# A reordered head: w_in pieces, packed codes and scales in another order, unit 0's keys and values first

**Profile.** The page is one execution under the profiler, slowest core; times in us unless marked ns, Lnnn a source line. Parts: engine busy times, 40 slices in busy tenths (PEclk is TensorE's granted clock), DMA queues, the critical chain, the costliest instruction groups (busy, mean ns, idle before and its releaser), DMA issues.

```text
span 183.6 us, 3181 instructions; the slowest of 8 cores (182.1 to 184.4 us)
## 1 busy us (share of the span) xinstructions
PE 174.0 (95%) x1348; PEld 138.2 (75%) x1348; DVE 134.8 (73%) x185; ACT 86.2 (47%) x105; POOL 7.9 (4%) x18
## 2 busy tenths in 40 slices
PE   7998889998988899999999999999999999999994
PEld 2776668874467897878878787787878878787762
DVE  3447479999797999999999889598787953613113
ACT  3126797434034963756727725553561574111200
POOL 0510002000000100100001001000100000000000
PEclk9999999999999999999999999999999999999999
DMA  5868999991001353623803700800520000000003
GB/s 109 260 187 257 320 336 320 245 224 41 0 4 57 86 118 78 138 44 86 175 0 108 152 0 0 175 0 2 123 52 0 0 4 0 0 4 0 0 0 114
DMA packets 4831, 17.53 MB, mean 95 GB/s; under 512 B 693, under 2 KB 972, under 8 KB 4690
## 3 DMA queue, kind: packets, MB, share of 16 engines
q1 hardware_dynamic: 3456, 11.01, 20.1%
q0 software_dynamic: 1216, 6.33, 16.0%
q10 hardware_dynamic: 146, 0.00, 0.0%
HBM read 10.62 MB, written 0.52 MB: 61 GB/s over the span
## 4 chain that ended last, share of the span: by engine, by line
PE 72%; DVE 11%; DMA 7%; issue 4%; ACT 2%; SPq 2%; POOL 1%; POOLq 0%; DVEq 0%
PE ps L544 43%; PE ps L569 23%; DMA packed_sb<-packed 7%; PE ps L523 4%; PE ps L457 1%; POOL early L268 1%; DVE parts_sb L744 1%; ACT w L299 1%; SPq L227 1%; DVE codes L700 1%; DVE region L807 1%; DVE region L824 1%; DVE x2T L879 1%; DVE region L819 1%; DVE region L829 1%
## 5 line engine op out<-in xcount | busy, mean ns | idle before, releaser
L544 PE MATMUL ps<-x2T,w 128*128 128x256 f16 (+1 forms) x480 | 43.8, 251 | 1.6 <-ACT x2T L364 1.4
L544 PE MATMUL ps<-x2T,early 128*128 128x256 f16 x384 | 43.2, 273 | 0.0
L544 PEld LDWEIGHTS ps<-x2T,w 128*128 128x128 f16 x480 | 38.9, 98 | 5.6 <-ACT x2T L364 1.8
L544 PEld LDWEIGHTS ps<-x2T,early 128*128 128x128 f16 x384 | 37.6, 98 | 4.3
L886 DVE SCALAR_TENSOR_TENSOR region<-region,undo,ps 128x512 f32<-128x512 f32 x16 | 11.9, 745 | 23.2 <-PE ps L544 23.2
L382 ACT ACTIVATE region<-region 128x512 f16<-128x512 f32 x16 | 10.1, 631 | 34.6 <-DVE region L886 34.6
L299 ACT ACTIVATE w<-codes 128x2048 f16<-128x2048 fp8e4 x12 | 22.8, 1900 | 4.1 <-DVE codes L700 4.1
L299 ACT ACTIVATE early<-codes 128x2048 f16<-128x2048 fp8e4 x12 | 22.7, 1896 | 0.0
L569 PE MATMUL ps<-w,region 128*128 128x256 f16 (+1 forms) x144 | 22.1, 308 | 0.0
L569 PE MATMUL ps<-early,region 128*128 128x256 f16 (+1 forms) x144 | 21.8, 308 | 0.0
L480 PE MATMUL ps<-early 128*128 128x256 f32 x80 | 18.9, 382 | 2.3 <-DMA early<-w_in 2.3
(11 more groups left out here) (117 smaller groups left out, 128.4 us busy)
## 6 DMA issues: line engine op xcount, KB each, us to landing
scl<-parts_sb POOLq DMA_DIRECT2D x8, 768.0 KB, 5.5
early<-w_in SPq DMA_DIRECT2D x10, 512.0 KB, 11.5
packed_sb<-packed SPq DMA_DIRECT2D x8, 384.0 KB, 5.0
w_out_sb<-w_out SPq DMA_DIRECT2D x1, 1024.0 KB, 11.9
region<-all_scales SPq DMA_DIRECT2D x1, 768.0 KB, 7.3
early<-p_rows SPq DMA_DIRECT2D x1, 256.0 KB, 3.0
out<-h SPq DMA_DIRECT2D x1, 256.0 KB, 2.1
out<-h SPq DMA_DIRECT2D x2, 128.0 KB, 1.9
```

The lines of the kernel that those rows point to most:

```text
L544: last = nc.tensor.matmul(ps[:, GATE_BANK + 2 * b + m, i * TOK + first:i * TOK + first + count], w[:, ws, m, 1 - kt // 2, at:at + P], x2T[ ...
```

**Old kernel.**

| what | value |
|---|---|
| median of 3 runs (185.74 to 208.44) | 185.77 us |
| the profiled execution's own time | 186.93 us |
| spans of its cores | 182.1 to 184.4 us |
| span of the core that the page shows | 183.6 us |
| TensorE busy, that core | 174.0 us (95%) |
| VectorE busy | 134.8 us (73%) |
| ScalarE busy | 86.2 us (47%) |
| chain of waits: TensorE's share | 72% |
| chain of waits: VectorE's share | 11% |
| chain of waits: DMA's share | 7% |

**Task.**

```python
h = E[ids] @ P.T                                  # 512 features
q, k, v, a, g = split(layernorm(h) @ w_in.T, 5)   # 16 heads of 32
q = q * rsqrt(mean(q * q) + eps);  k = tanh(k)
a = clip(sigmoid(a + 2), 0.6, 0.9995)
# per chunk of 64: prefix = cumprod(a); states = prefix * (state + cumsum(k * v / max(prefix, 1e-6)))
y = sigmoid(g) * (q * memory) + (1 - sigmoid(g)) * v
h = h + y @ w_out.T
x = layernorm(h)
# three 4096 x 512 weights (gate, up, down): 4-bit codes times a scale for each 32
h = h + (gelu(x @ Wg.T) * (x @ Wu.T)) @ Wd.T
```

**Patch.** The order of the ten pieces changes: unit 0's keys and values come ahead of unit 1's decay. Four `w_in` pieces are issued ahead of the gathers, and the packed codes of group 0 behind them; the scales move behind five pieces, `w_out` behind all ten, the codes of group 1 behind eight. The scales get a buffer shared with `h` and `xn2` in place of one shared with the values. The mean of P is one matmul on a VectorE sum. On VectorE unit 0's prefix, key-value product and scan run before the scales are split, and the shift and magnitudes of group 1 move behind the gating. On ScalarE and TensorE the lists are reordered to suit, with fewer warming matmuls; `x2_high(1)` runs before `convert(1, 0)`, and the first gate products start after both tiles' projections.

```diff
-PIECES = [(0, Q), (1, Q), (0, A), (1, A), (0, K), (0, V), (1, K), (1, V), (0, G), (1, G)]
+PIECES = [(0, Q), (1, Q), (0, A), (0, K), (0, V), (1, A), (1, K), (1, V), (0, G), (1, G)]
-WARM_FIRST, WARM_SECOND = 4, 3
+WARM_FIRST, WARM_SECOND = 4, 1
...
+        scales_sb = late[:, 0:MATS * GW].rearrange("p (m w) -> p m w", m=MATS)
...
# SyncE
             sp.dma_start(flat(p_sb), p_rows).then_inc(p_in, 16)
             load_w_in(0)
+            load_w_in(1)
+            load_w_in(2)
+            load_w_in(3)
+            sp.wait_ge(gathers_issued, 1)
             load_packed(0)
-            load_w_in(1)
-            sp.wait_ge(gathers_issued, 1)
-            load_w_in(2)
+            load_w_in(4)
             sp.dma_start(flat(scales_sb), all_scales).then_inc(scales_in, 16)
-            load_w_in(3)
-            load_w_in(4)
+            load_w_in(5)
+            load_w_in(6)
+            load_w_in(7)
+            load_packed(1)
+            load_w_in(8)
+            load_w_in(9)
             sp.dma_start(flat(w_out_sb), w_out).then_inc(w_out_in, 16)
-            load_packed(1)
-            for j in range(5, N_PIECES):
-                load_w_in(j)
...
# ScalarE
+            copy_wc(3)
+            square_q(0)
+            square_q(1)
             convert(0, 0)
-            copy_wc(2)
-            square_q(0)
-            convert(0, 1)
             root_q(0)
...
             key(0)
             value(0)
+            scale_scales()
+            copy_wc(6)
+            decay(1)
...
             root_second(0)
             x2_high(0)
-            copy_h(0)
             root_second(1)
+            nc.scalar.activation(warm[:, 3:4], bias[:, 0:1], ACT.Gelu_apprx_tanh)
+            x2_high(1)
             convert(1, 0)
-            x2_high(1)
+            convert(1, 1)
+            copy_h(0)
             copy_h(1)
...
# TensorE
             fold(0)
+            make_gram()
+            fold(1)
+            fold(2)
             turn_emb(0)
             turn_emb(1)
             make_z(0)
             make_z(1)
-            fold(1)
+            fold(3)
             turn_embs(0)
             turn_embs(1)
-            fold(2)
             make_q(0)
-            fold(3)
             make_q(1)
             fold(4)
...
             project(0, 0)
+            project(1, 0)
             open_sum(1)
-            project(1, 0).then_inc(attn_made, 1)
             project(0, 1)
-            project(1, 1).then_inc(attn_made, 1)
             turn_x2(0)
+            project(1, 1)
+            open_gates(0)
+            turn_x2(1)
+            open_gates(1)
...
# VectorE
-            norm_q(0)
-            shift_low(1)
-            invert_q(1)
+            invert_q(1)
+            scale_factors()
+            norm_q(0)
             norm_q(1)
+            prefix(0)
+            key_value(0)
+            weigh_key_value(0)
+            scan_memory(0)
             scales_high()
             scales_low()
             undo_factors()
-            prefix(0)
             prefix(1)
-            key_value(0)
-            weigh_key_value(0)
-            scan_memory(0)
-            magnitudes(1)
+            query_memory(0)
             key_value(1)
             weigh_key_value(1)
             scan_memory(1)
...
             x2_low(0)
+            shift_low(1)
+            scale_low(0, 1)
             second_stats(1)
             second_variance(1)
-            scale_low(0, 1)
+            magnitudes(1)
             second_norm(1)
             join_signs(1)
```

More of the change, by code:

```diff
@@ L98, in sem @@
             return ctx.enter_context(nc.semaphore(name))
-        h = sb("h", [P, TT, D], F32)
+        late = sb("late", [P, 2 * TT * D], F32)
+        h = late[:, 0:TT * D].rearrange("p (t d) -> p t d", t=TT)
+        xn2 = late[:, TT * D:2 * TT * D].rearrange("p (t d) -> p t d", t=TT)
+        scales_sb = late[:, 0:MATS * GW].rearrange("p (m w) -> p m w", m=MATS)
         x2T = sb("x2T", [P, 2, KT, TOK], F16)
-        xn2 = sb("xn2", [P, TT, D], F32)
         packed_sb = sb("packed_sb", [P, PACKED_SLOTS + 1, MATS * WORDS], U8)
@@ L150, in lm_layer @@
         mean = sb("mean", [P, P], F32)
+        p_sum = sb("p_sum", [P, P], F32)
         last_row = sb("last_row", [1, P], F32)
@@ L181, in lm_layer @@
         last_spread, last_copied, gathers_issued = sem("last_spread"), sem("last_copied"), sem("gathers_issued")
-        p_turned, pt_copied, mean_made, pc_ready, gram_made, gram_copied = (
-            sem("p_turned"), sem("pt_copied"), sem("mean_made"), sem("pc_ready"), sem("gram_made"),
+        p_summed, p_turned, pt_copied, mean_made, pc_ready, gram_made, gram_copied = (
+            sem("p_summed"), sem("p_turned"), sem("pt_copied"), sem("mean_made"), sem("pc_ready"), sem("gram_made"),
             sem("gram_copied"))
@@ L345, in value @@
             def value(u):
[L346 to L350, removed]
+                nc.scalar.activation(vs[:, u, :], piece(u, V), ACT.Copy).then_inc(v_copied, 1)
             def last_gate(t):
@@ L382, in ffn_high, with copy_last_row, copy_pt, copy_gram @@
                 nc.scalar.activation(inter[:, s % INTER_SLOTS, 0, :], th[:, s % 2, :], ACT.Copy).then_inc(inter_hi, 1)
+            def copy_last_row():
+                act.wait_ge(last_spread, 1)
+                nc.scalar.activation(emb, ps[:, LAST_BANK, 0:P].unsqueeze(1).broadcast_to([P, TT, P]), ACT.Copy)\
+                    .then_inc(last_copied, 1)
+            def copy_pt():
+                act.wait_ge(p_turned, 1)
+                nc.scalar.activation(pt_sb, ps[:, PT_BANK, :], ACT.Copy).then_inc(pt_copied, 1)
+            def copy_gram():
+                act.wait_ge(gram_made, 1)
+                nc.scalar.activation(gram[:, :], ps[:, GRAM_BANK, 0:P], ACT.Copy).then_inc(gram_copied, 1)
+            def scale_scales():
+                act.wait_ge(s_up_ready, 1)
+                act.wait_ge(scales_in, 16)
+                for m in range(MATS):
+                    nc.scalar.activation(parts_sb[:, 0, m, :], scales_sb[:, m, :], ACT.Copy, scale=s_up[:, m:m + 1])\
+                        .then_inc(scales_scaled, 1)
+            def first_gate():
+                nc.scalar.activation(sg[:, 0, :], piece(0, G), ACT.Sigmoid).then_inc(g_sig, 1)
             act.dma_start(ids_sb[:, :], ids).then_inc(ids_in, 16)
@@ L387, in _ @@
             nc.scalar.activation(warm[:, 0:1], bias[:, 0:1], ACT.Sqrt)
[L388 to L394, removed]
+            copy_last_row()
+            copy_wc(0)
+            copy_gram()
+            copy_pt()
+            copy_wc(1)
             copy_emb(0)
-            copy_wc(0)
             copy_emb(1)
@@ L399, in _ @@
             root_first(1)
-            copy_wc(1)
+            copy_wc(2)
             copy_embs(0)
             copy_embs(1)
+            copy_wc(3)
+            square_q(0)
+            square_q(1)
             convert(0, 0)
-            copy_wc(2)
-            square_q(0)
-            convert(0, 1)
             root_q(0)
[L408 to L414, removed]
             root_q(1)
@@ L419, in _ @@
             copy_wc(5)
-            decay(1)
-            convert(0, 2)
-            copy_wc(6)
             key(0)
             value(0)
+            scale_scales()
+            copy_wc(6)
+            decay(1)
             copy_wc(7)
+            value(1)
             key(1)
-            value(1)
             copy_wc(8)
+            convert(0, 1)
+            first_gate()
             copy_wc(9)
-            nc.scalar.activation(sg[:, 0, :], piece(0, G), ACT.Sigmoid).then_inc(g_sig, 1)
-            for t in range(TT):
-                last_gate(t)
+            last_gate(0)
+            last_gate(1)
+            convert(0, 2)
             nc.scalar.activation(warm[:, 2:3], bias[:, 0:1], ACT.Sqrt)
@@ L435, in _ @@
             x2_high(0)
+            root_second(1)
+            nc.scalar.activation(warm[:, 3:4], bias[:, 0:1], ACT.Gelu_apprx_tanh)
+            x2_high(1)
+            convert(1, 0)
+            convert(1, 1)
             copy_h(0)
-            root_second(1)
-            convert(1, 0)
-            x2_high(1)
             copy_h(1)
-            nc.scalar.activation(warm[:, 3:4], bias[:, 0:1], ACT.Gelu_apprx_tanh)
             for s in range(STEPS):
@@ L444, in _ @@
                 ffn_gelu(s)
-                if s % 2 == 0 and g < GROUPS:
+                if s % 2 == 0 and 0 < s and g < GROUPS:
                     convert(g, 1)
@@ L457, in keep_warm, with spread_last_row, make_mean, turn_p @@
                     nc.tensor.matmul(ps[:, WARM_BANK, :], zeros[:, 0:P], zeros[:, :], start=True, stop=True)
+            def spread_last_row():
+                pe.wait_ge(last_in, 16)
+                nc.tensor.matmul(ps[:, LAST_BANK, 0:P], ones[0:1, :], last_row[:, :], start=True, stop=True)\
+                    .then_inc(last_spread, 1)
+            def make_mean():
+                pe.wait_ge(p_summed, 1)
+                nc.tensor.matmul(ps[:, MEAN_BANK, 0:P], mean[:, :], p_sum[:, :], start=True, stop=True)\
```

(117 more changed lines are left out.)

4 lines of the change are left out of this document (removed).

**Predicted.** The prediction took VectorE's list in the head as the path: 2.5 (VectorE) + 1.0 (earlier q norm and keys) + 0.7 (x2 copy) = 4.2 us, so 185.77 - 4.2 = 181.6 us, range 179.3 to 185.0.

**After the run.** New time over old: 0.983, so faster.

The changed kernel takes 182.58 us (median of 4 runs, 182.3 to 182.92) where the kernel before takes 185.77. The ratio is 0.983, 95% interval 0.9802 to 0.9858: 1.4 to 2.0% faster, about 3.2 us. The prediction was 181.6 us in a range of 179.3 to 185.0. The time lies inside, the direction is right, and the gain is 1.0 us smaller than the 4.2 us that were summed up, on the other side of the 2% that I had given the larger chance. Times of about 208 us of the kernel before are executions in which the cores of one die show a lower granted clock (0.86), and no ratio uses them.

The account below looks back on a forecast made before the run.

Parts of the forecast that it names:

- The MLP is left alone: From the second tile's gate products on, TensorE runs without a gap that matters; the change leaves those 123.6 us alone.
- Both waits for pieces 3 and 5 go: In the head, TensorE's waits for w_in pieces 3 and 5, 1.44 and 1.79 us, should go; most was already hidden.
- VectorE's list is the path and loses 2.5 us: Ahead of the gating VectorE loses the shift (0.56), the wait in front of it (1.02) and the magnitudes (0.93).
- q's norm comes earlier: In the head, an earlier q norm and earlier keys should bring about 1 us more, an estimate.
- The x2 copy ahead of the conversion gives 0.7 us: x2_high(1) no longer stands behind a 1.91 us conversion; TensorE waited 0.70 us there.
- The rival named in the prediction: 2.25 MB ahead of the gathers delays them; q's norm starts some 5.5 us later, about 187 us; no own chance given.

**Why the prediction was nearly right in sum and wrong in its parts.**

The main cause of the 3.2 us: in the head, all that lies ahead of the MLP, TensorE no longer waits for weights, the first piece's aside (0.34 and 0.54 us on two cores). The input product's weights come in ten pieces, and TensorE first multiplies each one by the embedding projection (its fold). SyncE, which issues the transfers, stops at one point until the gathers of the embeddings are issued. Before, two pieces and the first codes stood ahead of that point; now four pieces do, and TensorE's list could be reordered to use them, four folds ahead of the q products. Before, the transfers ahead of the stop ran out: from 9 to 11 us the DMA engines were busy 0.09 to 0.45 of the time on the eight cores, and 0.87 to 1.09 in the changed kernel. With the old order of transfers put back and all new lists kept, the kernel took 1.0028 of the time before (0.9978 to 1.0078): nothing is left of the gain, and the DMA engines had little to do again (0.05 to 0.55). That the transfers are needed is thus shown. Whether they would be enough without the new lists is open, as the whole new order under the old lists was not run. Another change of order under the old lists, `w_out` behind all pieces and the codes of group 1 behind piece 7, made the kernel before 1.5% slower, as VectorE then waited for those codes.

Point by point, in medians over the cores:

- **The MLP is left alone.** Right: from the second token tile's gate products on, 123.57 us before and 123.35 after.
- **Both waits for pieces 3 and 5 go.** Right. But I called them mostly hidden behind VectorE, and gave them, an earlier norm of q and earlier keys 1.0 us together. This is the step of the mechanism that failed. Before, the pieces' lateness and VectorE's list bound at different times, and I summed up only the second. (The 3.2 us of these waits were those of core 7, the largest; the median core has 2.25 us.) With the old transfers alone put back TensorE waited for pieces 2 and 3 (0.6 and 1.8 us on core 0), the q products ended 3.3 us later, and the whole gain was lost.
- **VectorE's list is the path and loses 2.5 us.** The list from q's norm to the first token tile ready for its projection (gated) shrank by 3.0 us (21.3 to 18.3), so that is right as a count. As a path it holds for the old lists: with `w_out` and the codes of group 1 later, VectorE waited 2.88 us for codes and TensorE then waited 2.88 us for VectorE. In the new lists TensorE binds about as much: with the unpacking of group 1 (shift and magnitudes) put back, 1.5 us of work, TensorE idled only 0.7 us more, as the second half came back at the second tile's norm. So the 1.5 us of work in this term was worth 0.7.
- **q's norm comes earlier.** Wrong, and this is the term of the sum that was mis-sized: with earlier keys it was to bring 1.0 us, and q's norm came 0.7 us later (23.4 us before, 24.1 after), although its products were ready 1.6 us earlier. A conversion of 1.90 us on ScalarE was put between q's squares and their root, and five small operations (0.84 us) on VectorE ahead of the norm. With both behind the norm it started at 22.3 us, 1.8 earlier; yet TensorE's idle time fell by only 0.5 us. So this miss explains 0.5 us of the 1.0 by which the sum was too large, and more was not to be had from it, as TensorE's list waited for VectorE only 0.48 us up to the projection.
- **The x2 copy ahead of the conversion gives 0.7 us.** Right in mechanism and about in size: with the conversion put back ahead of this copy of the second tile's normalized activations, TensorE waited 0.76 us there.
- **The first fold was left out of the sum.** It starts 3.3 us earlier than before and takes 3.42 us in place of 1.89, since TensorE works at half rate then. It and the gram product, eight small matmuls beside it, are done only 0.6 us earlier, though 2.6 us of warming and mean matmuls in front of them were taken out.

The account of the outcome: the first tile is gated 2.3 us earlier (3.0 us of shorter list, 0.7 us of later norm), where I had said 3.5. From there to the second tile's gate products it is 14.0 us in place of 15.3, where I had said 0.7 us less. Of the further 0.6 us, 0.5 lie in the first tile's 96 gate and up products (5.97 us before, core 7, and 5.46 after, core 0); why they run faster was not looked into. Together 3.6 us in the traces, 3.2 us in the timed runs. The two misses partly cancel, and it is by this luck that the total came close.

The rival named in the prediction, gathers landing late behind 2.25 MB, did not come about. They landed 4.9 us after issue (core 0) in place of 3.2 (core 7), which the new order hides, as two more folds stand ahead of the first use.

**What to carry to other kernels.**

When two in-order engines are both nearly full, taking work off one moves the path to the other: count both lists to the point where they meet. Here 1.5 us of work removed gave 0.7. Look for the place where the engine that issues the transfers waits, and put enough in front of it to keep the DMA engines busy until it goes on. An order of transfers and the lists that consume them are planned together: the new lists with the old transfers gave nothing here, and two transfers moved under the old lists cost 1.5%. Where an operation is moved, look at what now stands between a value and its next user on each engine: a 1.9 us conversion and 0.84 us of small operations were set between q's sums and its norm, and taking them out let the norm start 1.8 us earlier.

**What the runs showed of the hardware.**

TensorE's first 9 to 11 us run at half rate on nearly every core, though it is busy nearly without a gap from 1.2 us on. Two stretches of that time, in the changed kernel on core 0 (columns: stretch, length, busy with count, granted clock, DMA share, GB/s):

```profile
1.00:3.00 2.00, 1.81 (x4) 1.00 0.58 111
...
7.00:9.00 2.00, 1.72 (x4) 1.00 0.97 340
```

The granted clock reads 1.00, the 2.4 GHz level, all along, while the same fold of eight matmuls takes 3.75 us here and 1.89 us behind it. That the early rate is the 1.2 GHz level is borne out by a fold in a later stretch in which the granted clock did read 0.50: it took 3.64 us (old order of transfers, core 6, at 19.82 us). So early durations, not the clock column, show this level. The Trainium skill, TensorE: Matmul & The Clock Gate, Part 1, states that the array starts at 1.2 GHz by default and that activity releases it, and it warns that the recorded clock events can't be fully trusted; this trace agrees with both. The moment differs from core to core: the first fold takes 3.75 us on cores 0 and 2, 2.84 on core 6, and 1.99 on one core with more warming. Work moved forward into this time costs up to twice its later duration.

A wait in the head can cost more than its own length. In the profiled executions of the kernel before and of the changed one no core's granted clock fell in the head. With the unpacking put back, TensorE waited 1.95 us for VectorE on all eight cores, and on two of them the granted clock then fell to 0.50: the eight projection matmuls behind the wait took 5.37 us in place of 3.67. With `w_out` and the codes later, it fell on four cores in or right behind waits of 2.7 to 3.1 us for VectorE and stayed at 1.00 on three others with waits of 2.9 to 3.6 us. So the same wait lowers the clock on one core and not on another, and as the slowest core sets the time, one core is enough.
